# Rebuilding the front end of a fused attention and expert kernel: raw experts parked where the next expert will stand, two batches of column maxima, values ahead of keys, seven store slots

## What was changed

- **Order of the fills.** In each group of eight, values come first and keys after; the first half's value weights are loaded and scaled first.
- **Layer norm.** ACT now writes the fp16 high half straight from x (`x_high`), in one pass; the fp32 normalised tile is made a second time by DVE for tiles 0 to 3 and by POOL for tiles 4 to 15 (`normalise`), and DVE subtracts. The DMA transposes of the first four tiles are gone; TensorE turns them as it turns the others.
- **Second half of the key/value weights.** Their low halves are made by POOL (`kv_piece_lo`: a scaling and a subtraction for each of 8 pieces), no longer by DVE.
- **Experts.** Raw expert e (0 to 5) is loaded into the area where the halves of expert e+1 will stand, experts 6 and 7 into two staging areas. Loads start at fills 10 to 22, one at 30. The maxima come in two batches (six experts, then two). ACT's high half of expert e waits until the low half of e-1 is done, since it writes over the raw data of e-1. DVE makes the low half in one instruction from the raw data; ACT's scaled copy and POOL's subtraction are gone. This runs at fills 38 to 53.
- **Routing.** `choose` to `place_experts` move from fills 25 to 37 to fills 28 to 35, `fill_ranks` from 29 to 31, `fill_hot` from fill 55 to fill 43.
- **Stores.** Seven slots in place of three. The gathered rows of the first two expert tiles are turned at fills 58 and 60, and the first expert product waits only for its own bank.
- **Addresses** of y, xg, kT, vs, yg and the score buffers move; DVE waits for the last stores of y at attention step 3 instead of 0.

```diff
-    BATCH = [(0, 1), (1, 2), (3, 2)] + [(5 + 2 * i, 2) for i in range(4)] + [(c, 1) for c in range(13, COLS)]
+    BATCH = [(0, 1), (1, 2), (3, 2), (5, NE - 2), (3 + NE, 2)] + [(c, 1) for c in range(13, COLS)]
...
+        we_raw = [lo_part(4096 * (e + 1), 4096, F32) for e in range(NE - 2)] + stage[0:2]
...
+                if f in (12, 14, 16, 18, 20, 22):
+                    load_expert((f - 12) // 2)
...
-                pool.wait_ge(we_scaled, e + 1)
-                pool.tensor_tensor(we[:, e, LO, :], expert_stage(e), we[:, e, HI, :],
-                                   ALU.subtract).then_inc(we_ready, 1)
...
+            for t in range(QT, NT):
+                normalise(t)
+            for m in (2, 3):
+                for i in range(4):
+                    kv_piece_lo(m, i)
             pool.wait_ge(rows_ready, 1)
...
+            pool.wait_ge(wkv_ready[1], 8)
             for j in range(TOP * NT):
                 pool.tensor_scalar(hot_row[:, j, :], iotap[:, :], rowf[:, j:j + 1], token[:, j // TOP:j // TOP + 1],
                                    ALU.is_equal, ALU.mult).then_inc(hot_done, 1)
...
             def expert_hi(e):
+                else:
+                    act.wait_ge(we_ready, e)
...
+            def expert_lo(e):
+                dve.wait_ge(we_hi, e + 1)
+                lower(we[:, e, LO, :], we_raw[e], we[:, e, HI, :], WE[e]).then_inc(we_ready, 1)
...
+                if f in range(38, 38 + 2 * NE, 2):
+                    expert_hi((f - 38) // 2)
...
+                if f in range(39, 39 + 2 * NE, 2):
+                    expert_lo((f - 39) // 2)
...
-                if f == 55:
-                    fill_hot()
+                if f == 43:
+                    fill_hot()
+                if f in (58, 60):
+                    slot_rows((f - 58) // 2)
```

More of the change, by code:

```diff
@@ L39, in attention_moe @@
     RING = 3
+    RING_KV = 7
     CH = P // R
@@ L503, in _ @@
                                    ALU.is_equal, ALU.mult).then_inc(hot_done, 1)
-            for e in range(4, NE):
-                expert_lo(e)
             pool.wait_ge(source_ready, 1)
+            pool.wait_ge(we_ready, NE)
+            for i in range(4):
+                pool.wait_ge(xrow_stored[i], 16 * NT // 4)
             for i in range(NS):
@@ L852, in inverse, with normalise @@
                                          op0=ALU.mult, op1=ALU.mult).then_inc(rstd_done, 1)
+            def normalise(t):
+                dve.wait_ge(rstd_done, 1)
+                if t >= 2:
+                    dve.wait_ge(xlo_done, t - 1)
+                dve.tensor_scalar(xn[:, t % 2, :], acc[:, t, :], rstd[:, t:t + 1], nmr[:, t:t + 1],
+                                  ALU.mult, ALU.add).then_inc(xn_done, 1)
             def low(t):
+                if t < QT:
+                    dve.wait_ge(xn_done, t + 1)
+                else:
+                    dve.wait_ge(pool_xn_done, t - QT + 1)
                 dve.wait_ge(xhi_done, t + 1)
@@ L976, in _ @@
             inverse(0)
[L977 removed]
+            for t in range(2):
+                normalise(t)
+                low(t)
             kv_max(0)
[L979 removed]
+            spread_mask(FOR_V0)
+            normalise(2)
             low(2)
[L981 removed]
+            spread_reduce(FOR_V0, few)
+            normalise(3)
             low(3)
[L983 to L985 removed]
+            spread_scales(FOR_V0, few).then_inc(a_scaled, 1)
+            for i in range(4):
+                kv_piece_lo(0, i)
             kv_max(1)
             gate_max()
[L988 to L990 removed]
+            spread_mask(FOR_K0)
             for f in range(FILLS_KV):
@@ L1355, in slot_rows @@
                 ins.then_inc(xg_filled, 1)
+            pe.wait_ge(consts, 8)
+            for t in range(2):
+                turn_x(t)
+            spread_turn(FOR_V0, few)
+            spread_all(FOR_V0, few)
+            for t in range(2, QT):
+                turn_x(t)
+            for f in range(FILLS_KV):
+                fill_kv(f)
+                if f == 0:
+                    spread_turn(FOR_K0, few)
+                if f == 1:
+                    spread_all(FOR_K0, few)
+                if f in TURN_AT:
+                    turn_x(TURN_AT[f])
+                if f == 9:
+                    pe.wait_ge(wg_done, 1)
+                if f in GATES_AT:
+                    for t in range(GATES_AT[f], GATES_AT[f] + 2):
+                        ins = gate(t)
+                    if t == NT - 1:
+                        ins.then_inc(gate_filled, 1)
+                if f == 13:
+                    spread_turn(FOR_KV1, few)
+                if f == 16:
+                    spread_all(FOR_KV1, few)
+                if f == 30:
+                    spread_turn(FOR_E, few)
+                if f == 31:
+                    fill_ranks()
+                if f == 34:
+                    spread_all(FOR_E, few)
+                if f == 40:
+                    spread_turn(FOR_LAST_E, few)
+                if f == 43:
+                    fill_hot()
+                if f == 44:
+                    spread_all(FOR_LAST_E, few)
+                if f in (58, 60):
+                    slot_rows((f - 58) // 2)
             def expert_product(i):
```

497 lines of the change are left out of this document (207 added, 290 removed).

## The computation

```python
xn = _layernorm(x, axis=-1)
x = x + attn(xn) + ffn(xn)
# attn: 32 query heads, 8 key/value heads, head size 128, causal softmax
q = (xn @ w_q).reshape(B, S, Hkv, g, D); k = (xn @ w_k)...; v = (xn @ w_v)...
probs = softmax(where(causal, einsum('bqhgd,bkhd->bhgqk', q, k) * scale, -inf))
attn = einsum('bhgqk,bkhd->bqhgd', probs, v) @ w_o
# ffn: 8 experts of 512 x 512, the 2 with the largest gate logit for each token
logits = xn @ W_gate + b_gate;  _, top_idx = top_k(logits, 2)
y_all = relu(einsum('bsd,edh->bseh', xn, W_e) + b_e)
ffn = take_along_axis(y_all, top_idx[..., None], axis=2).mean(axis=2)
```

## Baseline

| what | value |
|---|---|
| median of 3 runs | 1508.4 us (1506.7 to 1511.93) |
| the profiled execution, its own time | 1513.43 us |
| its span in the profile | 1511.5 us |
| last fill of the front end issued, expert part begins | 289.95 us into the span |
| TensorE busy | 1388.5 us, 92% of the span |

### Profiler output for the unedited kernel

The page is one execution under the profiler, slowest core; times in us unless marked ns, Lnnn a source line. Parts: engine busy times, 40 slices in busy tenths (PEclk is TensorE's granted clock), DMA queues, the critical chain, the costliest instruction groups (busy, mean ns, idle before and its releaser), DMA issues.

```text
span 1511.5 us, 22010 instructions
## 1 busy us (share of the span) xinstructions
PE 1388.5 (92%) x7435; PEld 668.6 (44%) x7435; DVE 962.4 (64%) x2702; ACT 884.1 (58%) x2083; POOL 328.2 (22%) x281
## 2 busy tenths in 40 slices
PE   3688667999999979999999999999999999999987
PEld 1343223445544434444444444444444444444443
DVE  6445353233367858776777777767777776777664
ACT  3445123555567646667576666766676666667663
POOL 0000192422251837112020211202020220202000
PEclk9789779999999999999999999999999999999999
DMA  8333353556456898554646666464655646455646
GB/s 292 125 112 113 110 161 98 156 193 198 152 123 135 152 130 155 118 117 84 133 84 132 113 112 126 84 133 84 124 117 108 134 84 130 88 116 101 106 98 174
DMA packets 400318, 192.82 MB, mean 128 GB/s; under 512 B 341392, under 2 KB 357776, under 8 KB 400080
## 3 DMA queue, kind: packets, MB, share of 16 engines
q1 hardware_dynamic: 394528, 172.80, 50.9%
q0 software_dynamic: 5680, 18.62, 4.8%
HBM read 71.06 MB, written 35.39 MB: 70 GB/s over the span
## 4 chain that ended last, share of the span: by engine, by line
PE 74%; DVE 16%; DMA 5%; ACT 3%; issue 1%; SPq 0%; DVEq 0%; ACTq 0%
PE sco L1224 22%; PE outb L1224 21%; PE gen L1224 19%; PE att L1224 11%; DVE high_half L1141 4%; DMA low_half<-low_half 2%; DVE low_half L1181 1%; DVE acc L1172 1%; DMA high_half<-in_L_ffn_W_e_dram 1%; DVE low_half L1159 1%; DVE low_half L1154 1%; DVE negmax L1147 1%; DVE cmax L871 1%; DMA krows<-high_half 1%; ACT high_half L633 1%
## 5 line engine op out<-in xcount | busy, mean ns | idle before, releaser
L747 ACT ACTIVATE high_half<-high_half,negmax,score_scale 128x32 f32<-128x32 f32 (+15 forms) x512 | 307.9, 602 | 234.4 <-DVE negmax L1147 232.1
L1224 PE MATMUL gen<-xt,high_half 128*128 128x512 f16 x1632 | 379.3, 383 | 0.0
L1141 DVE CUSTOM_DVE_ANT_0 high_half<-sco,causal 128x32 f32<-128x32 f32 (+15 forms) x512 | 197.7, 438 | 271.2 <-PE sco L1224 271.2
L1224 PE MATMUL outb<-high_half,low_half 128*128 128x512 f16 x1536 | 352.3, 379 | 16.7 <-DVE acc L1172 16.5
L775 ACT ACTIVATE low_half<-high_half,rinv 128x32 f16<-128x32 f32 (+15 forms) x512 | 224.1, 510 | 58.5 <-DVE rinv L1189 58.5
L1181 DVE SCALAR_TENSOR_TENSOR low_half<-high_half,rinv,low_half 128x32 f16<-128x32 f32 (+15 forms) x512 | 254.7, 559 | 1.9 <-ACT low_half L775 1.9
L553 POOL TENSOR_SCALAR high_half<-high_half,cscale 128x512 f32<-128x512 f32 x56 | 88.3, 1576 | 705.1 <-ACT high_half L717 361.6
L1224 PE MATMUL att<-low_half,high_half 128*128 128x512 f16 x960 | 229.8, 381 | 11.3 <-DMA low_half<-low_half 11.3
L1224 PEld LDWEIGHTS outb<-high_half,low_half 128*128 128x128 f16 x1536 | 147.5, 98 | 206.8 <-issue 21.9
L1224 PEld LDWEIGHTS gen<-xt,high_half 128*128 128x128 f16 x1632 | 159.4, 99 | 178.2 <-issue 7.7
L1224 PE MATMUL sco<-high_half,low_half 128*128 128x32 f16 (+15 forms) x1536 | 200.5, 279 | 4.4 <-DVE rowmax L1141 4.4
(11 more groups left out here) (141 smaller groups left out, 1123.0 us busy)
## 6 DMA issues: line engine op xcount, KB each, us to landing
yrows<-high_half SPq DMA_DIRECT2D x39, 256.0 KB, 2.9
krows<-high_half SPq DMA_DIRECT2D x32, 256.0 KB, 2.1
vrows<-high_half SPq DMA_DIRECT2D x32, 256.0 KB, 2.4
high_half<-in_L_ffn_W_e_dram SPq DMA_DIRECT2D x8, 1024.0 KB, 6.2
high_half<-in_L_attn_w_q_dram SPq DMA_DIRECT2D x8, 1024.0 KB, 5.8
high_half<-krows SPq DMA_DIRECT2D x32, 256.0 KB, 3.2
high_half<-vrows SPq DMA_DIRECT2D x32, 256.0 KB, 3.5
high_half<-in_L_attn_w_o_dram SPq DMA_DIRECT2D x8, 1024.0 KB, 6.4
```

Of the source, the lines that this page charges most:

```text
L747: last = act.activation(row, row, ACT.Exp, bias=negmax[:, i, c:c + 1], scale=score_scale[:, (it // B) % 2:(it // B) % 2 + 1], accum_out=ro ...
L1141: ins = dve.tensor_tensor_reduce(pr[i][:, a:a + w], sco[SCORE_BANK[f % FILLS_IT]][:, at:at + w], causal[:, S - w:S], 1.0, LOWEST, ALU.add, ...
L1224: ins = pe.matmul(dst, stat(a), mov(b), start=(i == 0 and m == 0), stop=(i == n - 1 and m == len(PARTS) - 1))
```

## Measured

The edit saved 5.0% of the run time.

The changed kernel took 1435.74 us (median of four runs, 1426.82 to 1437.35) against 1508.66 (four runs, 1506.7 to 1511.93) of the kernel before beside it: ratio 0.9502, 95% interval 0.946 to 0.9545. Forecast were 1430 and the range 1416 to 1454. The profiled execution has a span of 1435.1 us and an own time of 1437.35.

The account below looks back on a forecast made before the run. Order and waiting were taken as the bound, with 90 us lost to waits and low clock. Last fill at 214.4 against 290.0 saves 75.6, with the seam 78.5: 1508.4 - 78.5 = 1430 us, range 1416 to 1454.

Parts of the forecast that it names:

- Start: First fill of the front end: begins at 19.5 us, cold, over at 24.5; no change, bounds -1.5 to +1.5 us.
- Maxima: Expert maxima ahead of `spread_turn`: earlier loads are hidden, so TensorE's 53.6 us of waits go, with the clock lost behind them.
- Ranks: TensorE's ranks behind fill 31 wait for `choose_hot`: 1 us, bounds 0 to 3, no loss of clock.
- Stores: Seven slots for key/value stores cost nothing; with three again, the 5 us waits of the early fills return.
- Values' and keys' second half: POOL's `normalise` and weight pieces, from about fill 22 to near fill 30: hidden with 5 us to spare.
- Ring of experts: Fills 38 to 53: ACT and DVE halves take 5.7 us per two fills, 4 us behind in all; no stall.
- Hot rows: Behind fill 43 TensorE waits 10 us for POOL's rows plus 2 us of clock: 12 us, bounds 4 and 15.
- the DMA engines: Rival: loads and stores of fills 12 to 23 become the bound, 1447 us; 0.18 together with a slow ring.
- moved waits: Rival: half of the 90 us stays in other waits of the reworked order, 1460 us; chance 0.10.
- the lower clock level: Rival: short waits over all fills keep TensorE's clock low; 40 slow fills give 1538 us; slower, chance 0.03.
- Not hindered: Rival: DVE does not delay POOL's hot rows; wait 4 us with little loss of clock, 1422 us; chance 0.17.
- Seam: From last fill to expert product 5: last store lands in 2.1 us, 2.9 us gained, bounds 0 and 4.

Follow-up runs that it names:

- the two other kernels whose traces have it short: Changed kernel with ScalarE's second x tile copied ahead of four weight pieces: 1425.85 us; the same plus hot-row one-hot matmuls four fills later: 1422.62 us.
- the two traces above: Attention's start in the changed kernel (1435.74 us) and in that kernel with the second x tile copied ahead of four weight pieces (1425.85 us).
- The kernels with the order turned: w_q/w_o group loads asked for behind the step's transposing transfer: on the changed kernel 1521.02 us; with copy first and one-hots later too, 1510.67 us.

## Afterwards

### Why the prediction was right, and where it was off

By its own steps, in the profiled execution:

- **Start**, first fill over at 24.5 (bounds 1.5 either way): it was over at 26.7, 2.2 late and outside the bounds. This step failed. I priced VectorE's line to the scales, and there I was near: `normalise` of 128x512 took 0.542 us, inside 0 to 0.747. But TensorE's turn of tile 3 needs tile 1 copied, and that copy stands on ScalarE behind four weight pieces of 2.56 us together. I had not walked ScalarE's queue. The experiment with the copy first gives 2.3 of it back at fill 1. I had called the first fill cold: it took 5.00 us, but the profile gives a granted clock of 1.00 there, so the rows do not show that the clock is the reason.

```profile
L849 DVE TENSOR_SCALAR high_half<-acc,rstd,nmr 128x512 f32<-128x512 f32 x4 | 2.2, 542 | 0.0
```

  The Trainium skill ("VectorE: DVE Perf Modes", the perf-mode tier table) had led to an estimate of some 0.4; the measured 0.542 decides.
- **Maxima**: gone, as forecast; 2.3 us are left, 1.7 of them at the start. That a load's place makes such a wait is shown by the one late load, with its 6.4 us; how much of the 53.6 went with the loads and how much with the two batches in place of four is not separated. "Each wait costs twice" was 1.7 on 2.85 in the next fill there.
- **Ranks**: 2.0 for 1, within the bounds of 0 to 3, and no loss of clock, as priced: the three fills behind take 7.93. That was near an edge: with the copy edit and the one-hots later the same wait cost 1.7 more.
- **Stores**: nothing, as priced. My remark that three slots would bring waits of 5 us back fell. In the old order those waits came with a store of 12.03 us to landing; with three slots in the new order ScalarE's longest is 2.9, and hidden.
- **Values' and keys' second half**: POOL was in time; no wait for it. `normalise` took 0.844 us for the 1.58 that I took.
- **Ring of experts**: `expert_lo` 2.34 as worked out, two fills in 5.5 us (143.15 to 148.64), and no fill waited for `kv_low` behind fill 43, nor with the one-hots moved away.
- **Hot rows**: 10.9 us from `fill_hot` to its end, of which some 1.2 are the 32 matmuls themselves (0.78 for the first 21), which the sum had among the small products; with 2.2 of clock behind it (4.79 for 2.59) that is 11.9 for 12. The sum of its parts held too: rows 6.7 us longer than unhindered, for 6; and with the ring moved 5.5 us are left, 1.2 of them the matmuls, for the 4 of "even if nothing hinders". This was the one new wait foreseen. The Trainium skill ("GPSIMD Engine Reference", Key points) says that GpSimd and VectorE contend for their SBUF interfaces when VectorE has two SBUF inputs; the trace agrees, 2.45 us between two rows for 0.77.
- **Rivals**: ScalarE waited for no store of keys or values in the changed kernel, no fill between 45 and 57 waited for `kv_low`, and one slice alone has a granted clock under 0.9 (0.85 from 144 to 179 us, the hot rows' stretch). So neither the DMA engines nor moved waits nor the lower clock level took the gain. "Not hindered" needed rows of 0.79 throughout.
- **Seam**: product 5 16.6 us behind the last fill, for 16.4. The store landed in 2.00 us, for 2.1. The wait behind it had another name than mine, though: I let `spread_turn` wait for the loads that SP issues. VectorE's maximum of that load (L1078) found it landed, at 226.44; what ended last was the first store of y (`yrows`, 8.01 us), queued behind those loads on SP, for which `expert_out` (L1071) waited 2.7 us. The kernel before has the same wait, 2.5 us for a store of 7.75. Both hang on the moment at which SP comes free, so the sum held; that part is luck. **Attention**: 1201.5 for 1202.1, unchanged.

The span came out at 1435.1 for 1433.0. The start is 2.2 us over and the ranks 1.0; the hot rows are 0.1 under, the fills' other small terms 0.6 and the stretch behind product 5 0.6, which leaves the 2.1 with the seam's 0.2. The median is off by 5.7, and the larger part is no term of the sum: I took the profiled execution to be 5.0 us above the median, as before, and it was 1.6 above (3.4 of the 5.7). A difference of 8 us between executions can move such an offset. Two profiled executions of the changed kernel, both of the longer group of eight, have the wait at the attention's start (8.0 and 7.8 us). No execution of the shorter group was profiled; that the wait is what it lacks is inferred from the two other kernels whose traces have it short. I had called the attention "the same work: nothing"; between the two traces of before and after, which both have the long wait, that held.

What stays open: why the transposing transfer lands after 20 us in one execution and 13 in the next. In the two traces above the megabyte is asked for 2.44 us ahead of it (441.69 to 444.13) where it takes 20.24, and 3.22 us ahead (440.15 to 443.37) where it takes 12.96; the gathers of POOL run through both. The kernels with the order turned speak for its place behind the megabyte (12.2 us at most), but that place alone does not make it long (12.96 and 13.71 in two kernels); which moment decides is not shown. A swap of keys and values inside the old memory plan, and a return of the maxima to four batches, were not tried.

### What to carry to other kernels

Before moving work onto an engine, walk the queue of every engine that releases something behind the move: the new wait of 12 us and the missed 2 us of the start could both be read from the order and the old rows, one was and one was not. A wait of 3 to 8 us on TensorE cost its length and 1.7 to 2.5 us more in the next fill here, and one of 2.0 cost 1.7 more in one kernel and nothing in others; so a load that is one or two fills late costs more than it shows: give it slack first. And where a load and a latency-bound transfer share a queue, find who asks for each before turning them round: here the turn cost 85 us net to save 8.

### What the runs showed of the hardware that I had not expected

- A 128x312 instruction with two inputs took 0.47 us (L972) once no subtraction of POOL ran beside it; the same took 3.77 in the earlier trace rows. POOL's hot rows, with one input tile, did run beside it. POOL's rows of 128x128, in turn, lost 1.7 to 1.8 us for each `expert_lo` of 2.34 to 2.39, less than its length.
- POOL's scaling of 128x512 f32 by two scalars from `acc` into another tile took 0.844 us, the one-scalar form in place 1.56: one operand more did not make it longer. Whether working in place is what costs the difference is not shown.

```profile
L491 POOL TENSOR_SCALAR high_half<-high_half,cscale 128x512 f32<-128x512 f32 x8 | 12.5, 1561 | 0.0
L499 POOL TENSOR_SCALAR high_half<-acc,rstd,nmr 128x512 f32<-128x512 f32 x12 | 10.1, 844 | 76.0 <-DVE nmr L842 56.5 <-DVE low_half L858 19.5
```

- One kernel's executions fall into two groups 8 us apart on a single core, with the same instructions. Between kernels, the same transfer lands after 12.96 to 13.71 us or after 18.8 to 21.8; with the longer landing comes a wait of 6.5 us or more on TensorE.
